# Context attention with softmax: copies, shifts and exponents by pairs of heads, maxima from the copies

**Profile.** How to read it: one execution, slowest core, us unless ns; L and a number is a source line. 1 busy time by engine, 2 the same in 40 slices (tenths; PEclk the granted TensorE clock), 3 DMA queues, 4 the chain that set the end, 5 groups by cost and what they waited for, 6 DMA issues and landing times. The chain is left out here.

```text
span 3921.2 us, 73601 instructions
## 1 busy us (share of the span) xinstructions
PE 3746.8 (96%) x29918; PEld 2714.0 (69%) x29918; DVE 2212.4 (56%) x4864; ACT 1525.4 (39%) x3725; POOL 1012.3 (26%) x857
## 2 busy tenths in 40 slices
PE   8999999999999999999999999999999999999897
PEld 4777777777777777867756556666666666667785
DVE  4555555555555545535555413676676766766557
ACT  3233222232323323224433222555555555565444
POOL 2020201011010202002221021354554554553222
PEclk9999999999999999999999999999999999999999
DMA  4112222212121212120040574212212212101100
GB/s 151 61 59 65 65 65 65 65 55 72 48 65 44 80 42 85 54 71 23 24 134 28 169 263 127 63 20 66 65 24 66 63 26 64 52 20 31 37 2 23
DMA packets 159837, 254.81 MB, mean 65 GB/s; under 512 B 28112, under 2 KB 66640, under 8 KB 157712
## 3 DMA queue, kind: packets, MB, share of 16 engines
q1 hardware_dynamic: 121872, 188.15, 15.2%
q0 software_dynamic: 13104, 47.98, 3.7%
q10 hardware_dynamic: 24528, 13.96, 1.7%
HBM read 216.97 MB, written 33.10 MB: 64 GB/s over the span
## 5 line engine op out<-in xcount | busy, mean ns | idle before, releaser
L581 PE MATMUL swishmax_attended<-swishmax_weights_t,swishmax_context 128*128 128x128 f32 x4096 | 520.1, 275 | 3.4 <-DVE swishmax_values_t L505 3.4
L1561 POOL TENSOR_TENSOR context_partial<-context_partial,context_weights_t 128x512 f32<-128x512 f32 x300 | 382.4, 1275 | 466.4 <-ACT context_weights_t L1589 449.9
L435 ACT ACTIVATE swishmax_xes<-swishmax_score,swishmax_neg_max 128x512 f32<-128x512 f32 x256 | 177.1, 694 | 806.9 <-DVE swishmax_neg_max L470 806.9
L581 PEld LDWEIGHTS swishmax_attended<-swishmax_weights_t,swishmax_context 128*128 128x128 f32 x4096 | 487.9, 192 | 3.8 <-issue 3.8
L1770 PE MATMUL context_bank<-ahead_stream,ahead_staged 128*128 128x512 f32 x1024 | 485.3, 617 | 3.1 <-PEq L1138 1.7
L595 PE MATMUL swishmax_bank<-ahead_stream,ahead_w 128*128 128x512 f32 x1024 | 464.2, 596 | 7.4 <-DMA ahead_stream<-in_context_t_dram 7.4
L581 PE MATMUL swishmax_attended<-swishmax_weights_t,swishmax_sides 128*128 128x128 f32 x3072 | 384.9, 275 | 0.0
L581 PEld LDWEIGHTS swishmax_attended<-swishmax_weights_t,swishmax_sides 128*128 128x128 f32 x3072 | 363.6, 192 | 0.0
L1770 PEld LDWEIGHTS context_bank<-ahead_stream,ahead_staged 128*128 128x128 f32 x1024 | 189.0, 195 | 213.4 <-issue 199.0
L1779 PEld LDWEIGHTS context_bank<-ahead_w,ahead_stream 128*128 128x128 f32 x2304 | 276.9, 192 | 80.6 <-issue 55.3
L1670 DVE TENSOR_TENSOR context_weights_t<-context_weights_t,context_spread 128x512 f32<-128x512 f32 x512 | 314.7, 679 | 30.1 <-ACT context_spread L1585 25.9
(11 more groups left out here) (379 smaller groups left out, 5787.3 us busy)
## 6 DMA issues: line engine op xcount, KB each, us to landing
ahead_stream<-in_context_t_dram SPq DMA_DIRECT2D x78, 1024.0 KB, 6.1
swishmax_context<-in_context_dram POOLq DMA_DIRECT2D x32, 1024.0 KB, 5.7
swishmax_down<-_L_xattn_value_down_dram SPq DMA_DIRECT2D x64, 256.0 KB, 4.3
swishmax_up<-in_L_xattn_value_up_dram SPq DMA_DIRECT2D x32, 512.0 KB, 5.9
ahead_values<-ahead_staged SPq DMA_DIRECT2D x14, 1024.0 KB, 8.8
context_values<-ahead_values SPq DMA_DIRECT2D x56, 256.0 KB, 3.2
experts_w<-in_L_ffn_W_dram SPq DMA_DIRECT2D x16, 512.0 KB, 12.4
context_shift<-context_minima ACTq DMA_DIRECT2D x32, 256.0 KB, 4.8
```

The costliest lines, as they stand in the source:

```text
L435: nc.scalar.activation(xes[:, n % XES, r, :], score[r][:], ACT.Exp, bias=neg_max[:, e, r, c:c + 1]).then_inc(exped, 1)
L581: last = nc.tensor.matmul(product(i)[:, m, :], side(left, c, k, m), weights_t[:, n % 2, right, k, :], start=c == 0 and k == 0 and m == 0 a ...
L1561: link(nc.gpsimd.tensor_tensor(acc, acc, w_t[:, :, k, :], ALU.add))
```

**Starting point.**

| what | us |
|---|---|
| median of the runs | 3909.53 |
| span of the profiled execution | 3921.2 |
| TensorE (PE) busy in it | 3746.8 (96%) |
| the stage of the change, first to last scores | 2427.4 to 3595.9 |
| in 300 us of it (2800 to 3100), busy: PE, DVE, ACT, POOL | 280.81, 199.51, 169.63, 153.51 |
| fold of the maxima, 128x512, from SBUF and to SBUF: least, median, most | 0.691, 0.692, 1.357 |
| GpSimd's addition, 128x512: least, median, most | 1.260, 1.272, 1.751 |
| maximum of 128x256, median | 0.414 |
| shift of 128x512, median | 0.679 |

**Task.**

```python
q = query @ Wq.T + bq
k = key @ Wk.T + bk
v = value @ Wv.T + bv
q = q.reshape(B, T, NUM_HEADS, HEAD_DIM).transpose(0, 2, 1, 3)
k = k.reshape(B, S, NUM_HEADS, HEAD_DIM).transpose(0, 2, 1, 3)
v = v.reshape(B, S, NUM_HEADS, HEAD_DIM).transpose(0, 2, 1, 3)
scores = jnp.einsum('bhtd,bhsd->bhts', q, k) * scale
attn = jax.nn.softmax(scores, axis=-1)
ctx = jnp.einsum('bhts,bhsd->bhtd', attn, v)
ctx = ctx.transpose(0, 2, 1, 3).reshape(B, T, D_MODEL)
return ctx @ Wo.T + bo
```

**Change tried.** Scores lie in one tile of four banks. Copies, shifts and exponents take two heads (1024 columns) an operation. The maxima read the copies in SBUF, for all four heads at once (4x256 columns an operation, each waiting for the one before), after both copies of the chunk. TensorE writes a pair of banks again when its copy is done.

```diff
-        score = [s.ps(f"score{r}", [P, CH]) for r in range(HG)]
+        score = s.ps("score", [P, HG, CH])
...
-            return out + exps[:2] + minima[1:] + values[-1:] + exps[2:]
+            return out + exps[:1] + minima[1:] + values[-1:] + exps[1:]
...
-                        nc.scalar.copy(weights_t[:, n % SLOTS, r], score[r][:].rearrange("p (k q) -> p k q", q=P)).then_inc(copied, 1)
+                        nc.scalar.copy(weights_t[:, n % SLOTS, pair], score[:, pair].rearrange("p r (k q) -> p r k q", q=P)).then_inc(copied, 1)
...
-                        nc.scalar.activation(weights_t[:, n % SLOTS, r], weights_t[:, n % SLOTS, r], ACT.Exp).then_inc(exped, 1)
+                        nc.scalar.activation(weights_t[:, n % SLOTS, pair], weights_t[:, n % SLOTS, pair], ACT.Exp).then_inc(exped, 1)
...
                         if c == 0 and u:
                             dve.wait_ge(folded, u)
-                        elif c:
-                            dve.wait_ge(maxed, n * HG)
-                        for r in range(HG):
-                            dve.wait_ge(copied, n * HG + r + 1)
-                            if c == 0:
-                                scores_t = weights_t[:, n % SLOTS, r].rearrange("p k q -> p (k q)")
-                                nc.vector.tensor_tensor(highest[:, r], scores_t[:, 0:HALF], score[r][:, HALF:], ALU.max).then_inc(maxed, 1)
-                            else:
-                                last = nc.vector.tensor_tensor(highest[:, r], highest[:, r], score[r][:, 0:HALF], ALU.max)
-                        if c:
-                            link(last)
-                            for r in range(HG):
-                                nc.vector.tensor_tensor(highest[:, r], highest[:, r], score[r][:, HALF:], ALU.max).then_inc(maxed, 1)
+                        dve.wait_ge(copied, (n + 1) * PAIRS)
+                        lower, upper = (weights_t[:, n % SLOTS, :, k:k + 2].rearrange("p r k q -> p r (k q)") for k in (0, 2))
+                        if c == 0:
+                            link(nc.vector.tensor_tensor(highest[:], lower, upper, ALU.max))
+                        else:
+                            link(nc.vector.tensor_tensor(highest[:], highest[:], lower, ALU.max))
+                            link(nc.vector.tensor_tensor(highest[:], highest[:], upper, ALU.max))
...
-                        scores_t = weights_t[:, n % SLOTS, r]
-                        nc.vector.tensor_tensor(scores_t, scores_t, spread[:, r, :].unsqueeze(1).broadcast_to([P, DC, P]), ALU.add).then_inc(shifted, 1)
+                        scores_t = weights_t[:, n % SLOTS, pair]
+                        nc.vector.tensor_tensor(scores_t, scores_t, spread[:, pair].unsqueeze(2).broadcast_to([P, 2, DC, P]), ALU.add).then_inc(shifted, 1)
...
-                                if k == 0 and n:
+                                if k == 0 and n and r % 2 == 0:
 
-                                    pe.wait_ge(maxed, (n - 1) * HG + r + 1)
+                                    pe.wait_ge(copied, (n - 1) * PAIRS + r // 2 + 1)
```

More of the change, by code:

```diff
@@ L1382, in softmax_context @@
     HALF = CH // 2
+    PAIRS = HG // 2
     with ExitStack() as ctx:
@@ L1416, in softmax_context @@
         full_d, out_d = s.sem("full_d"), s.sem("out_d")
-        copied, maxed, folded = s.sem("copied"), s.sem("maxed"), s.sem("folded")
+        copied, folded = s.sem("copied"), s.sem("folded")
         exped = s.sem("exped")
@@ L1463, in act_step @@
             u, c = divmod(n, NCH)
-            exps = [("exp", *divmod(n - NCH - 1, NCH), r) for r in range(HG)] * (0 <= n - NCH - 1 < NU * NCH)
+            exps = [("exp", *divmod(n - NCH - 1, NCH), r) for r in range(PAIRS)] * (0 <= n - NCH - 1 < NU * NCH)
             minima = [(what, u - 1) for what in ("minima_out", "minima_in")] * (c == 0 and 1 <= u <= NU)
-            out = [("copy", u, c, r) for r in range(HG)] * (u < NU) + minima[:1] + [("spread", u - 1)] * (c == 1 and 1 <= u <= NU)
+            out = [("copy", u, c, r) for r in range(PAIRS)] * (u < NU) + minima[:1] + [("spread", u - 1)] * (c == 1 and 1 <= u <= NU)
             values = value_tiles(n)
             out += [("key", u + 1, c)] * (u + 1 < NU) + values[:len(values) - 1]
-            return out + exps[:2] + minima[1:] + values[-1:] + exps[2:]
+            return out + exps[:1] + minima[1:] + values[-1:] + exps[1:]
         def dve_step(n):
@@ L1474, in dve_step @@
             maxima = [("max", u, c)] * (u < NU) + [("fold", u)] * (c == NCH - 1 and u < NU)
-            shifts = [("shift", *divmod(n - NCH - 1, NCH), r) for r in range(HG)] * (0 <= n - NCH - 1 < NU * NCH)
+            shifts = [("shift", *divmod(n - NCH - 1, NCH), r) for r in range(PAIRS)] * (0 <= n - NCH - 1 < NU * NCH)
             heads = [("heads", u - 2)] * (c == 2 and u >= 2)
@@ L1552, in _ @@
                     u, c = divmod(n, NCH)
-                    pool.wait_ge(exped, (n + 1) * HG)
+                    pool.wait_ge(exped, (n + 1) * PAIRS)
                     w_t, acc = weights_t[:, n % SLOTS], partial[:, u % 2]
@@ L1570, in _ @@
                         n, r = u * NCH + t[2], t[3]
-                        act.wait_ge(scored_t, n * HG + r + 1)
+                        pair = slice(2 * r, 2 * r + 2)
+                        act.wait_ge(scored_t, n * PAIRS + r + 1)
                         if r == 0 and n == SLOTS - 2:
@@ L1582, in _ @@
                         if u:
-                            act.wait_ge(shifted, u * NCH * HG)
+                            act.wait_ge(shifted, u * NCH * PAIRS)
                         nc.scalar.copy(spread[:], shift[:]).then_inc(shift_spread, 1)
@@ L1587, in _ @@
                         n, r = u * NCH + t[2], t[3]
-                        act.wait_ge(shifted, n * HG + r + 1)
-                        nc.scalar.activation(weights_t[:, n % SLOTS, r], weights_t[:, n % SLOTS, r], ACT.Exp).then_inc(exped, 1)
+                        pair = slice(2 * r, 2 * r + 2)
+                        act.wait_ge(shifted, n * PAIRS + r + 1)
+                        nc.scalar.activation(weights_t[:, n % SLOTS, pair], weights_t[:, n % SLOTS, pair], ACT.Exp).then_inc(exped, 1)
                     elif what == "minima_out":
@@ L1640, in _ @@
                             dve.wait_ge(folded, u)
-                        elif c:
-                            dve.wait_ge(maxed, n * HG)
-                        for r in range(HG):
-                            dve.wait_ge(copied, n * HG + r + 1)
-                            if c == 0:
-                                scores_t = weights_t[:, n % SLOTS, r].rearrange("p k q -> p (k q)")
-                                nc.vector.tensor_tensor(highest[:, r], scores_t[:, 0:HALF], score[r][:, HALF:], ALU.max).then_inc(maxed, 1)
-                            else:
-                                last = nc.vector.tensor_tensor(highest[:, r], highest[:, r], score[r][:, 0:HALF], ALU.max)
-                        if c:
-                            link(last)
-                            for r in range(HG):
-                                nc.vector.tensor_tensor(highest[:, r], highest[:, r], score[r][:, HALF:], ALU.max).then_inc(maxed, 1)
+                        dve.wait_ge(copied, (n + 1) * PAIRS)
[5 more added lines that the diff above has]
+                            link(nc.vector.tensor_tensor(highest[:], highest[:], upper, ALU.max))
                     elif what == "fold":
-                        dve.wait_ge(maxed, (u + 1) * NCH * HG)
                         nc.vector.tensor_tensor(folded_max[:], highest[:, :, 0:P], highest[:, :, P:], ALU.max).then_inc(folded, 1)
@@ L1665, in _ @@
                         n = u * NCH + c
-                        dve.wait_ge(copied, n * HG + r + 1)
+                        pair = slice(2 * r, 2 * r + 2)
+                        dve.wait_ge(copied, n * PAIRS + r + 1)
                         if c == 0 and r == 0:
                             dve.wait_ge(shift_spread, u + 1)
-                        scores_t = weights_t[:, n % SLOTS, r]
-                        nc.vector.tensor_tensor(scores_t, scores_t, spread[:, r, :].unsqueeze(1).broadcast_to([P, DC, P]), ALU.add).then_inc(shifted, 1)
+                        scores_t = weights_t[:, n % SLOTS, pair]
+                        nc.vector.tensor_tensor(scores_t, scores_t, spread[:, pair].unsqueeze(2).broadcast_to([P, 2, DC, P]), ALU.add).then_inc(shifted, 1)
                     elif what == "heads":
@@ L1722, in _ @@
                                 rows = slice(r * HD, (r + 1) * HD)
-                                if k == 0 and n:
-                                    pe.wait_ge(maxed, (n - 1) * HG + r + 1)
-                                last = nc.tensor.matmul(score[r][:, k * P:(k + 1) * P], keys_t[rows, n % KEYS, k * P:(k + 1) * P],
+                                if k == 0 and n and r % 2 == 0:
+                                    pe.wait_ge(copied, (n - 1) * PAIRS + r // 2 + 1)
```

(5 more changed lines are left out.)

**Outcome.** Run time went up by 3.1%.

The changed kernel takes 4033.72 us (median of 4 runs, 4029.36 to 4035.07), the kernel before 3912.91 us beside it: ratio 1.031, 95% interval 1.0295 to 1.0325. It is about 121 us slower. The profiled executions have spans of 4032.2 and 3921.2 us, 111 us apart.

The account below looks back on a forecast made before the run. TensorE was taken to bound the stage. Delays of 4.4 us a unit, less about 0.3 us given back and units outside the worst order, became 3.2 us in 31 units, 100 us: 4010 us, range 3940 to 4060.

Parts of the forecast that it names:

- The score waits go: TensorE's 25.1 us of waits for maxima freeing score banks vanish; little gain remains, as the sums behind wait for GpSimd.
- Fold and additions exclude each other: VectorE's fold and GpSimd's additions keep each other out: fold 0.69 us alone, 1.36 us beside additions; SBUF maxima likewise, about 1.2 us.
- The sums come about 2.4 us later: In a unit's second chunk two maxima fall between GpSimd's additions, so TensorE's sums come about 2.4 us later.
- The fold ends about 2 us later: In the fourth chunk two additions, 1.33 us each, stand between or before maxima and fold, delaying its end about 2 us.
- 3.2 us of waits for each of 31 units: 4.4 us a unit, about 0.3 us given back, not every unit in the worst order: 3.2 us, 100 us in all.
- The strongest way to the other side: VectorE and GpSimd hardly hinder each other, score waits are clean gain: 25 us less, 3885 us; faster by over 0.3% given 0.07.

**Why the prediction was right.**

The main cause of the 121 us: the maxima now read both operands from SBUF, and such an operation of VectorE and an addition of GpSimd (also from SBUF) take turns: each waits until the other's is over, but for 0.13 to 0.15 us of its own duration. With the maxima reading the score banks in PSUM again, TensorE waiting for them, and all else left as changed, the kernel took 3911.07 us, the same as before (3909.34 us, ratio 1.0006). With the kernel before changed only so that the maxima read the copies in SBUF and TensorE waits for the copies, it took 4041.7 us (ratio 1.0342). And with GpSimd's additions cut to 4 of 128 columns a head, 0.22 us each, the changed kernel lost nothing: it took 3854.74 us, the kernel before with the same cut 3884.19 us.

The first two runs move the release of the score banks together with the source of the maxima, and no run moved one alone. That the source is what costs is argued from two things. The added time lies in the durations of the operations of VectorE and GpSimd, and a wait of TensorE for its banks is no part of these. And with the additions cut the changed kernel keeps the earlier release and loses nothing.

By the Trainium skill, page "SBUF — State Buffer", section "SBUF: two separate sides", an operation of VectorE with two SBUF inputs and an operation of GpSimd that reads SBUF share a pair of ports under an exclusive lock held for the whole instruction, and the other one blocks fully. The traces agree with that rule, but for the 0.13 to 0.15 us named above: four maxima of 256 columns took 5.31 us beside GpSimd's additions and 1.43 us without them, while maxima with one operand in PSUM stayed at 1.22 us beside the same additions.

Point by point:

- *The score waits go (25.1 us), and little of that remains, because the sums behind them wait for GpSimd.* Right: the waits went to zero and those of the sums rose from 11.1 to 80.0 us. In one unit's second chunk the sums waited 3.96 us instead of 0.49 us, and 1.8 of the 3.5 us more was time that the scores had given up. The cut additions fit: without these waits the changed kernel is 29 us faster. But they take the exclusion away as well, so they do not show this step by itself.
- *Fold and additions exclude each other; a maximum of 1024 columns takes about 1.2 us.* Right: 1.22 us free, 1.9 to 2.2 us where it had to wait for an addition; where it went first, the addition waited (three took 5.02 us instead of 3.98 us). The hint in the old trace was one kind of row, a fold of 0.69 us that took 1.36 us and ended 0.55 us after an addition's end.
- *The sums come about 2.4 us later in a unit's second chunk.* Too much: four additions took 7.03 us instead of 5.34 us in the units compared, 1.7 us more.
- *The fold ends about 2 us later in the fourth chunk.* Right: 5.2 us instead of 3.3 us after the copies.
- *3.2 us of waits for each of 31 units, 100 us, 4010 us in all.* The total is a little small: the stage grew by 106.2 us, 3.4 us for each of 31 steps from unit to unit, and the whole by about 121 us, to 4033.72 us, inside the range of 3940 to 4060. That it came so close is partly luck, since two misses offset each other. The waits were put too high: TensorE was idle 80.4 us longer over the span, 2.6 us a unit. And TensorE's clock was left out: its busy time rose by 30.6 us with the same 29918 instructions, though it fell by 24.7 us on the scores (189.8 to 165.1 us). The granted clock over 2500 to 3400 fell from 0.98 to 0.91; right after one wait of 3.96 us it was 0.50 for 4.5 us. The key products' busy time alone rose from 469.8 to 503.3 us with nearly the same recorded count.
- *The strongest way to the other side, 3885 us if the engines hardly hinder each other.* Its condition did not hold here. Where it was made to hold, by the cut additions, the change was worth 29 us, close to the 25 us named. That closeness is no check of the 25 us, since in the kernel before with the cut the waits of the scores for the maxima were only 16.7 us.

The two ways of the loss, additions that reach the sums late and a fold that reaches the transposes late, were not parted by a run. In the waits they are 69 and 47 us more, and they form one chain: fold, transposes, row minima, DMA, exponents, additions, sums. How much either would cost alone is open.

**What to carry to other kernels.**

Before an operand of VectorE moves from PSUM to SBUF, look at what GpSimd does in the same stretch: in this kernel a second SBUF operand turned two engines that overlapped into two that took turns, and neither the free duration of the operation nor its instruction count showed it. A row whose longest duration is well above its median (the fold: 0.692 and 1.357 us), set beside the end of the other engine's operation, showed the hindrance before the change was made. And a wait that goes at one stop of an in-order engine is only a gain if the next stop has slack: here the next stop, the sums, already waited 0.49 us, so it had none.

**What the runs showed of the hardware beyond that.**

- A recorded duration includes the time an instruction was kept out: GpSimd's last addition of a chunk has a median of 2.128 us instead of 1.272 us, and GpSimd's busy time rose by 141 us with no more work. A busier engine in the page can be a blocked one.
- In these two runs the shorter operation lost more. With maxima of 1024 columns GpSimd's last additions grew by about 0.86 us in the median; with maxima of 256 columns GpSimd's additions stayed at 1.300 us in the median, VectorE was held up for about 1 us at each of four maxima (5.31 us for 1.43 us of work), and the kernel took 4041.7 us instead of 4033.72 us.
- With the waits gone from the scores, TensorE's busy time on them fell too, though each product kept its duration: 189.8 us (mean 293 ns) before, 158.2 us (mean 293 ns) with 1024-column maxima from the banks, where TensorE waits once a chunk instead of once a head. Stops between heads were booked as busy time: in one chunk of the kernel before, the first products of the last three heads start 0.33 us apart (2845.43, 2845.76, 2846.09), at the pace of the maxima that free their banks, and 32 products are recorded over 2.05 us instead of 1.17 us. So the waits' rows of 29 us understate what the scores lost.
